# Attention row maximum from the high parts alone: four 32-row TensorE tiles and one DVE max over 2048 keys, with the chunk loops written out

### What does this kernel compute?

```python
# layer 0
q = (x @ w_q).reshape(b, L, 24); k = (x @ w_k).reshape(b, L, 24); v = (x @ w_v).reshape(b, L, 24)
beta = softmax(einsum('bqd,bkd->bqk', q, k), axis=-1)
x = gamma * (einsum('bqk,bkd->bqd', beta, v) @ w_o) + x
# layer 1: x + the sequence block of the one scan direction that a small selector picks per image
xn = layernorm(x) * norm_w + norm_b
h = seq @ fc1_w.T + fc1_b                       # 192 -> 384
h = gelu(depthwise_conv3(h) + conv_b)           # along the sequence
out = x + h @ fc2_w.T + fc2_b                   # 384 -> 192
```

### Which lines change?

A unit of the row maximum becomes 128 queries x 2048 keys. Four matmuls of 32 contraction rows each, on the four row groups of PE, multiply the high part of the queries by the high part of the keys into the banks 0 to 3, and one DVE maximum reads all four banks. There are 64 units per image in place of 128, and 4 of these 32-row matmuls in each in place of 2 of 128 rows. Since every unit uses the same four banks, PE waits for the maximum before. A new tile KH holds the high key parts, eight chunks spread over the four row groups; QC holds the high query part four times. 16 units (8 query tiles) are made ahead, in place of 24 of the old ones (6 tiles). The hidden products of the feed-forward stage use banks 4 and 5 in turn in place of three banks. The loops over the chunks are written out.

```diff
-QT = 4
-FIRST = TC + 2
+KB = 4
+QT = NCH // KB
+FIRST = 2 * TC
 AHEAD = FIRST * QT
-PAIRS = NT * QT
+UNITS = NT * QT
+UNITS_OF = (7, 7, 7, 7, 8, 8, 4, 0)
...
-        MP = sb("MP", [P, FIRST, QT])
+        KH = sb("KH", [P, QT * CH], F32R)
+        MP = sb("MP", [P, NT, QT])
...
-        def hidden_bank(m):
-
-            return 3 + (M1 - 1 - m)
...
+        def hidden_bank(c, m):
+
+            return 4 + (c * M1 + m) % 2
...
+                for c in (2 * i, 2 * i + 1):
+                    g = c % KB
+                    sp.dma_start(KH[g * G:(g + 1) * G, (c // KB) * CH:(c // KB + 1) * CH].bitcast(F32),
+                                 KA[G:2 * G, c * CH:(c + 1) * CH].bitcast(F32)).then_inc(parts_copied[i], 16)
+
+            def load_queries(tile, tiles, loaded):
+
+                for g in range(KB):
+                    sp.dma_start(QC[g * G:(g + 1) * G, (tile % FIRST) * P:(tile % FIRST + tiles) * P].bitcast(F32),
+                                 QA[0:G, tile * P:(tile + tiles) * P].bitcast(F32)).then_inc(loaded, 16)
...
-                nc.vector.tensor_reduce(where, PS[:, bank:bank + 2, :], AX.XY, ALU.max).then_inc(max_done, 1)
...
+            def take_max(b, unit):
+
+                dve.wait_ge(s1_done, b * UNITS + unit + 1)
+                nc.vector.tensor_reduce(MP[:, unit // QT, unit % QT:unit % QT + 1], PS[:, 0:KB, :], AX.XY,
+                                        ALU.max).then_inc(max_done, 1)
...
+            def attend(b, j):
+
+                units = UNITS_OF[j]
+                if units == 0:
+                    for h in range(2):
+                        add_layer0(b, j - 1, h)
+                        token_statistics(b, j - 1, h)
+                    sum_weighted(b, j - 1)
+                for u in range(units):
+                    take_max(b, units_before(j) + u)
+                    if j > 0:
+                        if u in (0, 2):
+                            add_layer0(b, j - 1, u // 2)
+                        if u in (1, 3):
+                            token_statistics(b, j - 1, u // 2)
+                    if u == 3:
+                        join_max(b, j + 1)
+                    if j > 0 and u == units - 1:
                         sum_weighted(b, j - 1)
...
-                        ahead(n, i + 1, (3 * u, 3 * u + 1))
-                        halos(b, i * 2 + (u + 2), u)
-                        last_tap(b, i * 2 + (u + 1), 1 - u)
-                        ahead(n, i + 1, (3 * u + 2,))
-                        add_layer1(b, i * 2 + u)
-                        first_tap(b, i * 2 + (u + 2), u)
...
+                for c in range(NCH - 2):
+                    ahead(n, 2 * c + 2)
+                    halos(b, c + 2, c % 2)
+                    last_tap(b, c + 1, 1 - c % 2)
+                    ahead(n, 2 * c + 3)
+                    add_layer1(b, c)
+                    first_tap(b, c + 2, c % 2)
...
-                    ins = nc.tensor.matmul(PS[:, bank + h, :], QC[:, slot * P:(slot + 1) * P], keys, start=True, stop=True)
+            def scores_for_max(b, unit):
+
+                tile, half = unit // QT, unit % QT
+                slot = tile % FIRST
+                pe.wait_ge(max_done, b * UNITS + unit + 1)
+                carry(pe)
+                for g in range(KB):
+                    rows = slice(g * G, (g + 1) * G)
+                    ins = nc.tensor.matmul(PS[:, g, :], QC[rows, slot * P:(slot + 1) * P],
+                                           KH[rows, half * CH:(half + 1) * CH], start=True, stop=True)
                 ins.then_inc(s1_done, 1)
...
                         if g == 1:
-                            maxima(2 * q)
+                            maxima(q)
                             if with_out and q in (1, 2):
                                 output_projection(b, j - 1, q - 1)
-                            if q == 4:
-                                maxima(2 * q + 1)
-                            if q == 4 and units:
+                            if q == 5 and j < NCH - 1:
                                 if with_out:
 
                                     pe.wait_ge(x1_ready, b * (2 * NCH) + j * 2 + 2)
                                 maximum_row(b, j + 1)
                             if with_out and q == 7:
                                 transpose_xn(b, j - 1, 1)
-                            if q != 4:
-                                maxima(2 * q + 1)
...
-                            pe.wait_ge(h_ready, b * (NCH * M1) + c * M1 + (m + 1))
...
+                            pe.wait_ge(h_ready, b * (NCH * M1) + c * M1 + (m + 2))
...
+                for c in range(NCH):
+                    if c < NCH - 2:
+                        hidden(c + 2)
+                    if c < NCH - 1:
+                        ahead(2 * c + 2)
+                        project_out(c, c % 2, 2 * c + 3)
+                    else:
+                        if n is not None:
+                            maximum_row(n, 0)
+                        project_out(c, c % 2)
```

More of the change, by code:

```diff
@@ L132, in conv_seq_two_layers @@
         first_loaded = sem("first_loaded")
-        qt_loaded = [sem(f"qt_loaded{k}") for k in range(4)]
+        qt_loaded = [sem(f"qt_loaded{k}") for k in range(FIRST // 2)]
         s1_done = sem("s1_done")
@@ L190, in score_bank, with units_before @@
         def score_bank(j, t):
-            return (4, 5, 0, 1)[t % 4] if isinstance(j, int) and j == NCH - 1 else 4 + t % 2
+            return (4, 5, 0, 1)[t % 4] if j == NCH - 1 else 4 + t % 2
         def row_bank(j):
-            return 3 if isinstance(j, int) and j == 0 else 7
-        def hidden_bank(m):
-            return 3 + (M1 - 1 - m)
-        def ahead_bank(quarter, k):
-            return (0, 2, 0, 6, 0, 6)[k] if isinstance(quarter, int) and quarter == 0 else 0
+            return 3 if j == 0 else 7
+        def hidden_bank(c, m):
+            return 4 + (c * M1 + m) % 2
+        def units_before(j):
+            return AHEAD + sum(UNITS_OF[:j])
         def carry(engine):
@@ L247, in prepare, with next_queries @@
                     if c == 6:
-                        first_tiles(n)
+                        load_queries(0, FIRST, first_loaded)
                 for i in range(1, NCH // 2):
                     copy_parts(n, i)
[L252 to L260, removed]
+            def next_queries(n, pair):
+                sp.wait_ge(s1_done, n * UNITS + (pair - FIRST // 2) * 2 * QT + 2 * QT)
+                load_queries(2 * pair, 2, qt_loaded[pair % (FIRST // 2)])
             def residual(b, j):
@@ L265, in residual, with attention @@
                 sp.dma_start(XR[:, :, :], chunk_of(x_t, b, j)).then_inc(xr_loaded, 16)
[L267 to L274, removed]
-                    residual(b, j)
[L277 to L282, removed]
+            def attention(b):
+                pair = FIRST
+                for j in range(NCH):
+                    residual(b, j)
+                    while pair < NT // 2 and (pair - FIRST // 2 + 1) * 2 * QT <= units_before(j + 1):
+                        next_queries(b, pair)
+                        pair += 1
             def store(b, c):
@@ L288, in _ @@
             prepare(0)
-            first_window(0)
+            for pair in range(FIRST // 2, FIRST):
+                next_queries(0, pair)
             with sp.Fori(0, B - 1) as b:
@@ L294, in _ @@
                 prepare(b + 1)
-                with sp.Fori(0, NCH - 2) as c:
+                for c in range(NCH):
                     store(b, c)
-                first_window(b + 1)
-                store(b, NCH - 2)
-                store(b, NCH - 1)
+                    if c % 2 == 1:
+                        next_queries(b + 1, FIRST // 2 + c // 2)
             attention(B - 1)
@@ L354, in weigh @@
                 pool.tensor_tensor(xv, xv, B2[:, :].unsqueeze(1).broadcast_to([P, TC, C]), ALU.add).then_inc(x1b_ready, 1)
-            def attention(b):
-                with pool.Fori(0, NCH - 1) as c:
+            with pool.Fori(0, B) as b:
+                with pool.Fori(0, NCH) as c:
                     statistics(b, c)
                     weigh(b, c)
[L361 to L367, removed]
         @block.scalar
@@ L457, in attend @@
                             copy_xnt(b, j - 1, 0 if t == 27 else 1)
-                    if with_max and t == 17:
+                    if with_max and t == 21:
                         maximum_row(b, j + 1)
@@ L462, in attention @@
                 maximum_row(b, 0)
[L463 to L466, removed]
+                for j in range(NCH):
+                    attend(b, j, j < NCH - 1, j > 0)
             def hidden_chunk(b, c, s):
@@ L492, in feed_forward @@
                 hidden_chunk(b, 1, 1)
[L493 to L497, removed]
+                for c in range(NCH - 2):
+                    middle_tap(b, c + 1, 1 - c % 2)
+                    gelu(b, c, c % 2)
+                    hidden_chunk(b, c + 2, c % 2)
                 middle_tap(b, NCH - 1, 1)
@@ L588, in sum_weighted @@
```

(126 more changed lines are left out.)

40 lines of the change are left out of this document (13 added, 27 removed).

### What did one profiled run look like?

How to read it: one execution, slowest core, us unless ns; L and a number is a source line. 1 busy time by engine, 2 the same in 40 slices (tenths; PEclk the granted TensorE clock), 3 DMA queues, 4 the chain that set the end, 5 groups by cost and what they waited for, 6 DMA issues and landing times. The chain is left out here.

```text
span 2879.4 us, 47965 instructions
## 1 busy us (share of the span) xinstructions
PE 2677.8 (93%) x12860; PEld 1499.6 (52%) x12860; DVE 1963.1 (68%) x2885; ACT 1902.2 (66%) x3324; POOL 472.4 (16%) x1164
## 2 busy tenths in 40 slices
PE   6999899998999988999889998899998999999978
PEld 3454465544655446554565545655455554565536
DVE  5786587855777467784767846787477884777725
ACT  3577656775567755777557775577755777557755
POOL 0122101321012310222102220023200223002220
PEclk8999999999999999999999999999999999999989
DMA  3000210012100121001210011100211002010001
GB/s 96 23 26 23 76 40 28 26 30 68 48 27 20 30 74 44 26 25 38 59 45 25 26 50 52 46 21 25 72 35 41 26 18 83 27 42 23 22 6 44
DMA packets 140936, 112.06 MB, mean 39 GB/s; under 512 B 9546, under 2 KB 135466, under 8 KB 140810
## 3 DMA queue, kind: packets, MB, share of 16 engines
q1 hardware_dynamic: 140810, 110.35, 13.3%
HBM read 51.60 MB, written 25.17 MB: 27 GB/s over the span
## 5 line engine op out<-in xcount | busy, mean ns | idle before, releaser
L551 DVE TENSOR_REDUCE MP<-PS 128x1 f32<-128x1024 f32 (+1 forms) x1024 | 1222.3, 1219 | 421.4 <-PE PS L833 419.0
L450 ACT ACTIVATE PE_<-PS 128x512 f32<-128x512 f32 x2048 | 1104.8, 594 | 409.2 <-PE PS L916 400.0
L916 PE MATMUL PS<-QA,KA 128*128 (+1 forms) x2048 | 732.4, 438 | 20.6 <-ACT PE_ L450 13.5
L833 PE MATMUL PS<-KA,QC 128*128 128x512 f32 (+1 forms) x2048 | 664.7, 431 | 19.0 <-issue 14.7
L916 PEld LDWEIGHTS PS<-QA,KA 128*128 128x128 f32 x2048 | 349.1, 190 | 553.1 <-ACT PE_ L450 464.1
L888 PE MATMUL PS<-PE_,V 128*32 128x512 f32 x4096 | 550.2, 609 | 0.1
L833 PEld LDWEIGHTS PS<-KA,QC 128*128 128x128 f32 x2048 | 378.2, 193 | 131.7 <-issue 45.3
L1014 PE MATMUL PS<-XNT,W 96*128 (+1 forms) x768 | 364.9, 628 | 19.9 <-issue 19.9
L325 POOL TENSOR_TENSOR TMP<-ST 128x4 f32<-128x4 f32 x192 | 35.9, 203 | 1922.4 <-DVE ST L582 1922.4
L1043 PE MATMUL PS<-W,T 128*128 128x192 f32 x1536 | 284.0, 339 | 39.3 <-DVE X L720 26.9
L1043 PEld LDWEIGHTS PS<-W,T 128*128 128x128 f32 x1536 | 265.4, 198 | 63.1 <-ACT T L487 56.1
(11 more groups left out here) (81 smaller groups left out, 1772.9 us busy)
## 6 DMA issues: line engine op xcount, KB each, us to landing
XL<-in_x SPq DMA_DIRECT2D x64, 384.0 KB, 3.7
XR<-in_x SPq DMA_DIRECT2D x64, 384.0 KB, 3.3
out_x<-X SPq DMA_DIRECT2D x64, 384.0 KB, 2.6
QC<-QA SPq DMA_DIRECT2D x208, 64.0 KB, 1.9
QA<-QA SPq DMA_DIRECT2D x64, 128.0 KB, 2.3
KA<-KA SPq DMA_DIRECT2D x64, 128.0 KB, 2.4
QC<-QA SPq DMA_DIRECT2D x8, 384.0 KB, 3.0
W<-in_fc SPq DMA_DIRECT2D x2, 288.0 KB
```

The source lines that it names most:

```text
L450: nc.scalar.activation(PE_[:, t % PS_SLOTS, :], PS[:, score_bank(j, t), :], ACT.Exp).then_inc(exp_done, 1)
L551: nc.vector.tensor_reduce(where, PS[:, bank:bank + 2, :], AX.XY, ALU.max).then_inc(max_done, 1)
L833: ins = nc.tensor.matmul(PS[:, bank + h, :], QC[:, slot * P:(slot + 1) * P], keys, start=True, stop=True)
L916: nc.tensor.matmul(PS[:, score_bank(j, t), :], KA[:, t * P:(t + 1) * P], QA[:, bass.ds(j * CH, CH)], start=True, stop=True).then_inc(s2_do ...
```

### How long did it take before?

| | |
|---|---|
| median of 3 runs | 2887.24 us (2886.9 to 2887.95) |
| span of the profiled execution | 2879.4 us |
| PE busy | 2677.8 us, 93% |
| DVE busy | 1963.1 us, 68% |
| ACT busy | 1902.2 us, 66% |
| GpSimd (POOL) busy | 472.4 us, 16% |
| hardware DMA queue | 110.35 MB, 13.3% of 16 engines' span |

### What was expected?

The prediction took PE to bound attention before the change and DVE after it: 2887 us, less 128 saved in attention, plus 16 for the first image's maxima, gave 2775, stated as 2780 us, range 2690 to 2870.

### Faster or slower?

The edit cost 10.2% of the run time.

The changed kernel takes 3180.43 us (3176.07 to 3188.2) against 2887.24 us: a ratio of 1.1022 with a 95% interval of 1.0995 to 1.1049. It is slower by 293 us; the prediction was 2780 us.

The account below looks back on a forecast made before the run.

Parts of the forecast that it names:

- PE bounds attention, busy 15.00 us of 15: In attention, PE was taken as the limit; removing 16 product pairs and adding short units cuts it to 22 us per chunk.
- DVE would set the end: In attention after the change, DVE's maxima, other work, handovers and last group make a chunk 24.5 us, saving 128 us in all.
- The row tiles run side by side: In the maximum units, four 32-row matmuls overlap, so a unit holds PE for about 0.4 us.
- row tiles one after another: Strongest way to slower: a unit costs PE 1 us, a chunk 29 us, the kernel about 2980 us; slower given 0.08.
- A maximum of 2.28 us: On DVE, one maximum over 2048 columns takes 2.28 us; seven make 16.0 us of a chunk.
- I count nothing: In feed-forward, about 1 us less PE products per chunk against 0.9 us more DVE and a PE wait: no net change.
- The start: Ahead of the first attention, the first image's maxima stand alone, unbuffered, and add 16 us.

### Why was the prediction wrong?

The kernel got slower by 293 us, mainly for two causes. The larger one is in attention: the maxima over 2048 columns, 2.29 us for 1.22 and all in the same four banks, delay both the work behind them in DVE's order and PE's next unit. With the maximum over 1024 of the 2048 columns and nothing else changed, the kernel took 2964 us in place of 3180, and attention fell from 237.5 to 215.9 us per image, the value of the kernel before. The other is in feed-forward: the hidden products had lost one of three banks. The old kernel with two banks took 3001 us for 2885; the changed kernel with three, and with maxima over three banks in that stage, took 3067 for 3180. In the last image, whose feed-forward stage has no maxima, the third bank alone brought the stage from 92.1 to 82.1 us. No run had both causes away at once.

- **"PE bounds attention, busy 15.00 us of 15." Wrong, and the step that failed first.** The prediction took 8 us of old products out of a chunk of 27.0 us and put 7 short units in, so that PE would need 22 us, DVE would set the end, and the chunk would take 24.5 us. But a group of four key tiles lasts 3.10 us with four of the old maximum products in it and 3.10 us with the four row tiles: PE and ACT hand each other two score banks, and the products stand in the gaps of that loop. With half of the maximum products left out of the old kernel's attention, some 26 us of PE per image (104 products, an estimated 0.25 us each) bought 8 us. That PE's row showed no gap was no sign: its weight loads were busy for 7.98 us of the same 15. The Trainium skill says so, in Perfetto Trace Analysis, section "Identifying the Most-Contended Engine": matmul busy time is a poor measure of how near TensorE is to its limit, and the share of peak arithmetic together with the busy share of the weight loads a better one. By the weight loads, at 52% of the span before the change, PE had room, and the run with half of the products agrees.
- **The row tiles run side by side: right.** Four of them took 0.51 us where a pair of 128-row products took 0.76. The Trainium skill's TensorE: Matmul & The Clock Gate, section "Why this matters for your kernels", gives 3.07 times for four such tiles; the trace agrees that they overlap, but no run has one alone, so the factor was not measured. So the way in which the prediction saw a slower kernel, row tiles one after another, is not what happened, though it named a time (2980 us) on the right side.
- **A maximum of 2.28 us: right (2.289), and its place in the sum wrong.** The prediction added seven maxima, 4 us of other DVE work and 1.5 us of handovers into one DVE chain of 24.5 us. A chunk took 31.2 us, and DVE was busy for only 136 us of an image's 237.5 us of attention. What was missing are the chains that start in DVE: the statistics of the last chunk now end at 14.7 us of a chunk and not at 11.6, POOL's steps on them at 19.5 and not 16.3, while ACT reaches the normalisation at about 16.6 us and, in order, makes no exponentials until they are there. That is a wait of 2.9 us in each of chunks 1 to 5, where there was none. PE then idles for 2.0 us, and its clock falls to 1.2 GHz: the product with V takes 1.9 us for 1.07, and the sixth group, in which it stands, 4.14 us for 3.06. By the times of the eight groups, a chunk's 3.6 us more are 1.0 in the third, where PE waits for the maximum before, 2.1 in the fifth, where it idles, 1.1 in the sixth, where the clock is low for 2.7 us, and 0.3 in the seventh; the other four are 0.9 shorter together. With the statistics moved ahead of the third maximum, the wait fell from 155 to 16 us over the run and the kernel took 3084 us; the other part of the loss, PE's wait for the maximum before, grew from 128 to 178 us, so in that order a part of what the one gives is paid for with the other. No run kept the waits and took the low clock away, so their shares are read from the trace alone; with the short maximum, time at the low clock in attention was 6 us per image for 31, the 6 of the kernel before.
- **"I count nothing" for feed-forward: wrong by 12 us per image.** The prediction looked at the maximum between the halves of the output product, which costs 0.34 us of waiting each time. It passed over the third bank. The third hidden product waits for ACT's emptying of the first, 0.9 us, and then runs for 1.98 us in front of the output products for which ACT waits; before, it was done by the time ACT had ended the gelu of another chunk. In an image PE waits 7.6 us for the emptying and 3.6 us for maxima. The maxima were not free either: with the short ones the stage took 101.8 us for 106.3. How much the product's own time, moved in front of ACT's wait, adds was not measured apart.
- **The start: 30 us and not 16.** A unit took 3.29 us, and 16 of them 52.4 us from first to last, where 24 old ones took some 31. The first product also started 7.6 us later (60.8 for 53.2 us); 4.6 us of that is PE's wait for the last copy of the keys into KH, and the last product ahead of that wait came 2.9 us later as well.
- **What the written-out loops gave was not counted.** ACT has 17 table loads in the trace for 57 before, of 1.28 us each; with three hidden banks the changed kernel's feed-forward is 4.3 us shorter than the old one's in the last image, where there are no maxima. The loops were not changed by themselves. The Trainium skill's ScalarE activation tables: per-element evaluation and per-set limits, section "Table sets in the compiler and the runtime", says that the back end places the loads per block; the fewer loads without loop bodies agree with it.

### What carries over to other kernels?

Before taking work off an engine that looks full, look at one period of its loop and ask what the period is made of: if two engines hand each other two buffers, work in the gaps costs little, and taking it away buys little (here 8 us for some 26). A longer instruction on an engine that works in order delays what stands behind it (here the statistics, by 3.1 us in a chunk); follow each such item to the engine that waits for it, here from DVE through GpSimd to ScalarE and on to PE. And when a change takes a buffer from a stage that it doesn't mean to touch, price that first: one PSUM bank of three was worth 116 us of 3001 in the old kernel, and 10 us of 92 in a feed-forward stage of the changed one.

### What did the runs show of the hardware?

- The granted clock answered to short idling: PE was busy for 0.99 us of one stretch of 3 us, and in the next the clock was 0.51; it was back at 0.92 in the one after. Over the run, the records have PE at 1.2 GHz for 488 us in place of 182.
- With the loops written out, 40 of 57 table loads of ScalarE were gone, 51 us of its time at 1.28 us each. All three runs with loops have 57 and all four without have 17.
- Two causes of a slowdown may each look like the whole of it. The old kernel with two hidden banks lost 116 us, more than the 96 us that the changed kernel lost between its attentions. The last image's feed-forward stage, without maxima, shows that the third bank is worth more in the kernel with loops: there the stage takes 86.4 us on three banks and 105.8 on two, written out 82.1 and 92.1. That the table loads make this difference is read from the timeline, where each stands in ACT's order, and was not tried by itself.
